# The 32x32 triangular inverse of a delta-rule kernel built from two 16x16 blocks on VectorE and a corner on TensorE

## The diff under test

The matrix is split in 16x16 blocks. The elimination runs for the two diagonal blocks together (a view with a block axis), 14 columns instead of 30. The result is transposed (`turned`), the first block is also transposed by itself (`top_rows`), and TensorE forms the corner in two products: the lower left part times the last block (slot 19), moved by ScalarE to `mid`, then the first block times `mid` (slot 21). VectorE adds the masked corner to `turned` and scales it into `inv_t`. `k0` of the next group moves from slots 21 and 22 to 22 and 23, the normed rows `x_n` move from `neg_b_gram` to `square`, and `norm_x` waits for another semaphore.

```diff
+B = C // 2
...
-        x_n = neg_b_gram[:].rearrange("p u j -> p (u j)").rearrange("p (s n) -> p s n", s=NT)
+        x_n = square[:].rearrange("p a b v -> p (a b v)").rearrange("p (s n) -> p s n", s=NT)
...
-        inv = sb("inv", [C, C])
-        outer = sb("outer", [16 * 16])
+        inv_flat = sb("inv", [2 * B * (C + 1)])
+        inv = inv_flat[:, 0:C * C].rearrange("p (i j) -> p i j", j=C)
+        inv_blocks = inv_flat[:].rearrange("p (b s) -> p b s", b=2)[:, :, 0:B * C].rearrange("p b (i j) -> p b i j", j=C)
+        outer = sb("outer", [2 * (B // 2) * (B // 2)])
+        turned = sb("turned", [Q4 * NC, C])
         inv_t = sb("inv_t", [Q4 * NC, C])
...
+        rows_and_mid = late_rows[:, 4]
+        top_rows = rows_and_mid[:, 0:Q4 * NC * B]
+        mid = rows_and_mid[:, Q4 * NC * B:2 * Q4 * NC * B]
...
-        f_rows = [f_sb] * (groups - 3) + [x_n, f_sb, x_in]
+        f_rows = [f_sb] * (groups - 3) + [neg_b_gram[:].rearrange("p u j -> p (u j)").rearrange("p (s n) -> p s n", s=NT), f_sb, x_in]
...
-                "x0 x1", "f1.1", "g1.0",
-                "g1.1 k0.0", "k0.1", "")
+                "x0 x1", "f1.1 e", "g1.0",
+                "g1.1 o", "k0.0", "k0.1")
...
+            def corner_tiles(dst, lhs, rhs_of):
+
+                for u in range(Q4 * NC):
+                    for h in range(H4):
+                        r = slice(C * h, C * h + C)
+                        m = lhs(r, u)
+                        last = pe.matmul(dst[C * h:C * h + m.shape[1], B * u:B * u + B], m, rhs_of(r, u), start=True, stop=True)
+                    if u % 8 == 7 and u < Q4 * NC - 1:
+                        yield last
+                yield last
+
+            def lower_times_last(g, body):
+                b = open_bank("e", body)
+                pe.wait_ge(inv_turned.sem, inv_turned.after(g, 1))
+                for last in corner_tiles(b, lambda r, u: neg_b_gram[r, u], lambda r, u: turned[r, u, B:]):
+                    yield
+                last.then_inc(mid_full.sem, 1)
+
+            def first_times_mid(g, body):
+                b = open_bank("o", body)
+                pe.wait_ge(inv_turned.sem, inv_turned.after(g, 2))
+                pe.wait_ge(mid_made.sem, mid_made.after(g, 1))
+                for last in corner_tiles(b, lambda r, u: top_rows[r, B * u:B * u + B], lambda r, u: mid[r, B * u:B * u + B]):
+                    yield
+                last.then_inc(corner_full.sem, 1)
...
-                    pe.wait_ge(invt_made.sem, invt_made.after(g, 2))
+                    pe.wait_ge(invt_made.sem, invt_made.after(g, 1))
...
+            def move_mid(g):
+                act.wait_ge(mid_full.sem, mid_full.after(g, 1))
+                act.activation(mid, bank[bank_no["e"]][:], ACT.Copy).then_inc(mid_made.sem, 1)
+
             def norm_x(g):
-                act.wait_ge(inv_begun.sem, inv_begun.after(back(g, 1), 1))
+                act.wait_ge(scales_made.sem, scales_made.after(back(g, 1), 7))
...
+                    if n == 20:
+                        move_mid(g0)
...
-                dve.wait_ge(xt_full.sem, xt_full.after(g, 2))
+                dve.wait_ge(mid_full.sem, mid_full.after(back(g, 1), 1))
...
             def begin_inverse(g):
 
                 dve.wait_ge(gram_masked.sem, gram_masked.after(g, Q4))
-                dve.wait_ge(invt_made.sem, invt_made.after(back(g, 1), 1))
-                dve.transpose(inv[:].rearrange("p i j -> p j i"),
+                dve.wait_ge(inv_turned.sem, inv_turned.after(back(g, 1), 2))
+                dve.transpose(inv.rearrange("p i j -> p j i"),
                               neg_b_gram[:].rearrange("p u j -> p j u")).then_inc(inv_begun.sem, 1)
 
                 dve.wait_ge(inv_begun.sem, inv_begun.after(g, 1))
-                dve.memset(inv[:].rearrange("p i j -> p (i j)")[:, 0:C * C:C + 1], 1.0).then_inc(inv_begun.sem, 1)
+                dve.memset(inv_flat[:, 0:C * C:C + 1], 1.0).then_inc(inv_begun.sem, 1)
+                dve.memset(inv[:, B:, 0:B], 0.0).then_inc(inv_begun.sem, 1)
 
             def eliminate(g, js):
 
                 s = inv_step
                 for j in js:
-                    n = C - 1 - j
-                    o = outer[:, 0:n * j].rearrange("p (i c) -> p i c", c=j)
+                    n = B - 1 - j
+                    o = outer[:, 0:2 * n * j].rearrange("p (b i c) -> p b i c", b=2, c=j)
                     if j == 1:
-                        dve.wait_ge(inv_begun.sem, inv_begun.after(g, 2))
+                        dve.wait_ge(inv_begun.sem, inv_begun.after(g, 3))
                     else:
                         dve.wait_ge(s.sem, s.after(g, 2 * j - 2))
-                    dve.tensor_tensor(o, inv[:, j + 1:, j:j + 1].broadcast_to([P, n, j]),
-                                      inv[:, j:j + 1, 0:j].broadcast_to([P, n, j]), ALU.mult).then_inc(s.sem, 1)
+                    dve.tensor_tensor(o, inv_blocks[:, :, j + 1:, j:j + 1].broadcast_to([P, 2, n, j]),
+                                      inv_blocks[:, :, j:j + 1, 0:j].broadcast_to([P, 2, n, j]), ALU.mult).then_inc(s.sem, 1)
                     yield
                     dve.wait_ge(s.sem, s.after(g, 2 * j - 1))
-                    dve.tensor_tensor(inv[:, j + 1:, 0:j], inv[:, j + 1:, 0:j], o, ALU.add).then_inc(s.sem, 1)
+                    dve.tensor_tensor(inv_blocks[:, :, j + 1:, 0:j], inv_blocks[:, :, j + 1:, 0:j], o, ALU.add).then_inc(s.sem, 1)
                     yield
 
             def turn_inverse(g):
-                dve.wait_ge(inv_step.sem, inv_step.after(g, 2 * (C - 2)))
-                dve.wait_ge(u_full.sem, u_full.after(back(g, 1), NC))
-                dve.transpose(inv_t[:].rearrange("p u i -> p i u"), inv[:]).then_inc(invt_made.sem, 1)
+                dve.wait_ge(inv_step.sem, inv_step.after(g, 2 * (B - 2)))
+                dve.wait_ge(invt_made.sem, invt_made.after(back(g, 1), 1))
+                dve.wait_ge(invt_rest.sem, invt_rest.after(back(g, 1), 1))
+                dve.transpose(turned[:].rearrange("p u i -> p i u"), inv).then_inc(inv_turned.sem, 1)
+                if g == 0:
+                    dve.wait_ge(lo_made["v"], 1)
+                dve.transpose(top_rows.rearrange("p (u j) -> p j u", j=B),
+                              inv.rearrange("p i j -> p j i")[:, 0:B]).then_inc(inv_turned.sem, 1)
+
+            def add_corner(g):
+                dve.wait_ge(corner_full.sem, corner_full.after(g, 1))
+                dve.scalar_tensor_tensor(turned[:, :, B:], bank[bank_no["o"]][:].rearrange("p (u i) -> p u i", i=B), upper_rows[:],
+                                         turned[:, :, B:], ALU.mult, ALU.add).then_inc(corner_added.sem, 1)
 
                 cs = slice(0, SCALED_FIRST)
-                by_chunk = inv_t[:].rearrange("p (q c) i -> p q c i", q=Q4)[:, :, cs]
-                dve.wait_ge(invt_made.sem, invt_made.after(g, 1))
-                dve.tensor_tensor(by_chunk, by_chunk, neg_b[parity(g)][:, :, cs][:, :, :, None].broadcast_to([P, Q4, SCALED_FIRST, C]),
+                dve.wait_ge(corner_added.sem, corner_added.after(g, 1))
+                dve.wait_ge(u_full.sem, u_full.after(back(g, 1), SCALED_FIRST))
+                dve.tensor_tensor(inv_t[:].rearrange("p (q c) i -> p q c i", q=Q4)[:, :, cs],
+                                  turned[:].rearrange("p (q c) i -> p q c i", q=Q4)[:, :, cs],
+                                  neg_b[parity(g)][:, :, cs][:, :, :, None].broadcast_to([P, Q4, SCALED_FIRST, C]),
                                   ALU.mult).then_inc(invt_made.sem, 1)
...
-                    if n >= 11:
-                        js = (1, 2, 3, 7, 10, 13, 16, 19, 21, 23, 25, 28, C - 1, C - 1)[n - 11:n - 9]
+                    if 11 <= n < 18:
+                        js = (1, 2, 3, 5, 7, 9, 12, B - 1)[n - 11:n - 9]
                         beside += (eliminate(g0, range(*js)),)
                     weave(*beside)
                     if n == 2 and g0 == 0:
@@ -1192,8 +1254,12 @@
                         make_beta(g0)
                     if n == 10:
                         turn_keys(g0)
+                    if n == 17:
+                        turn_inverse(g0)
                     if n == 20:
                         turn_values(g0)
+                    if n == 22:
+                        add_corner(g0)
...
-                if front:
-                    turn_inverse(g0)
...
-                pool.wait_ge(invt_made.sem, invt_made.after(g, 1))
+                pool.wait_ge(corner_added.sem, corner_added.after(g, 1))
+                pool.wait_ge(u_full.sem, u_full.after(back(g, 1), NC))
                 for q in range(Q4):
                     units = slice(NC * q + SCALED_FIRST, NC * q + NC)
-                    last = pool.tensor_tensor(inv_t[:, units], inv_t[:, units],
+                    last = pool.tensor_tensor(inv_t[:, units], turned[:, units],
```

More of the change, by code:

```diff
@@ L95, in build @@
         mask_rows = sb("mask_rows", [C])
+        upper_rows = sb("upper_rows", [1])
         minus_half = sb("minus_half", [Q4 * NC])
```

(32 more changed lines are left out.)

## What the kernel has to compute

```python
def attn(x):                       # B=8, T=2048, D=512, 16 heads of 32
    q = l2norm(silu(causal_conv1d(x @ Wq, cq_w, cq_b))) / sqrt(32)
    k = l2norm(silu(causal_conv1d(x @ Wk, ck_w, ck_b)))
    v = silu(causal_conv1d(x @ Wv, cv_w, cv_b))
    gate, beta = x @ Wg, sigmoid(x @ Wb)
    def step(S, qkvb):             # for every head, row after row
        err = (v_t - k_t @ S) * b_t
        S = S + outer(k_t, err)
        return S, q_t @ S
    o = rms_norm(scan(step, 0, (q, k, v, beta))) * nw * silu(gate)
    return o @ Wo
x = x + layernorm(attn(layernorm(x)))
x = x + layernorm(mx_quantised(layernorm(x)) @ mx_quantised(weight).T + bias)
```

## Baseline

| | |
|---|---|
| median of 3 timed runs | 748.89 us (748.08 to 749.3) |
| profiled execution | 751.83 us, span of its slowest core 750.0 us |
| PE busy | 581.5 us (78%) |
| PEld busy | 400.7 us (53%) |
| DVE busy | 588.2 us (78%) |
| ACT busy | 301.2 us (40%) |
| POOL busy | 358.0 us (48%) |
| chain that ended last | DVE 46%, PE 24%, issue 12%, POOL 11%, ACT 5% |

### Profiler output for the unedited kernel

How to read it: one execution, slowest core, us unless ns; L and a number is a source line. 1 busy time by engine, 2 the same in 40 slices (tenths; PEclk the granted TensorE clock), 3 DMA queues, 4 the chain that set the end, 5 groups by cost and what they waited for, 6 DMA issues and landing times.

```text
span 750.0 us, 32897 instructions; the slowest of 8 cores (740.4 to 750.0 us)
## 1 busy us (share of the span) xinstructions
PE 581.5 (78%) x14459; PEld 400.7 (53%) x14459; DVE 588.2 (78%) x1294; ACT 301.2 (40%) x741; POOL 358.0 (48%) x467
## 2 busy tenths in 40 slices
PE   1469349969996899889968996989698978589455
PEld 0345227657764775467536753676467644465122
DVE  2677995798889889998799888979797859833673
ACT  2356205433534372436333732464335533323232
POOL 3023431442563567355755676456755574522342
PEclk9978667856888899999979998999899998669786
DMA  6500000010001000000200001000100010001001
GB/s 196 185 1 2 29 0 3 32 59 4 3 3 59 3 4 5 30 4 4 59 30 3 5 33 56 3 4 5 57 3 4 3 58 4 3 3 60 29 28 56
DMA packets 10461, 21.29 MB, mean 28 GB/s; under 512 B 976, under 2 KB 976, under 8 KB 10320
## 3 DMA queue, kind: packets, MB, share of 16 engines
q1 hardware_dynamic: 10320, 19.20, 7.9%
HBM read 15.01 MB, written 4.19 MB: 26 GB/s over the span
## 4 chain that ended last, share of the span: by engine, by line
DVE 46%; PE 24%; issue 12%; POOL 11%; ACT 5%; DMA 1%; POOLq 0%; SPq 0%; DVEq 0%; ACTq 0%
DVE inv L1090 12%; DVE outer L1086 11%; DVE acc L999 7%; PE bank L496 4%; PE bank L497 3%; PE bank L498 3%; PE bank L607 2%; PE chain_ps L543 2%; DVE inv L1070 2%; PE bank L531 2%; PE bank L589 2%; DVE inv_t L1096 2%; POOL neg_b_gram L1350 1%; DVE w_part L951 1%; POOL v_tok L356 1%
## 5 line engine op out<-in xcount | busy, mean ns | idle before, releaser
L999 DVE SCALAR_TENSOR_TENSOR acc<-raw,params,acc 128x256 f32<-128x256 f32 x288 | 146.1, 562 | 19.3 <-ACT acc L708 19.3
L1090 DVE TENSOR_TENSOR inv<-inv,outer 128x30 f32<-128x30 f32 (+14 forms) x240 | 103.5, 431 | 7.6
L1086 DVE TENSOR_TENSOR outer<-inv 128x30 f32<-128x30 f32 (+14 forms) x240 | 88.6, 369 | 6.8
L607 PE MATMUL bank<-w_f,late_rows 128*128 128x512 f32 x128 | 72.0, 698 | 9.4 <-ACT gate L733 8.9
L589 PE MATMUL bank<-w_o,o_gated 128*128 128x512 f32 x128 | 65.2, 636 | 10.4 <-issue 10.4
L743 ACT ACTIVATE u_sb<-chain_ps 128x128 f32<-128x128 f32 x64 | 17.9, 280 | 120.3 <-PE chain_ps L543 120.1
L531 PE MATMUL bank<-kq 32*32 32x64 f32 x2048 | 57.8, 226 | 7.4 <-issue 7.3
L1364 POOL TENSOR_TENSOR o_rstd<-o_var,minus_half 128x16 f32<-128x16 f32 x16 | 48.3, 3033 | 28.4 <-DVE o_var L1112 28.4
L739 ACT ACTIVATE rhs<-chain_ps 128x128 f32<-128x128 f32 x64 | 17.8, 279 | 93.3 <-PE chain_ps L543 93.2
L531 PEld LDWEIGHTS bank<-kq 32*32 32x32 f32 x2048 | 36.4, 107 | 31.8 <-issue 31.3
L543 PE MATMUL chain_ps<-rhs,inv_t 32*32 32x32 f32 x2048 | 32.0, 202 | 25.4 <-DVE inv_t L1101 20.1
(11 more groups left out here) (178 smaller groups left out, 1660.6 us busy)
## 6 DMA issues: line engine op xcount, KB each, us to landing
x_in<-in_x_dram SPq DMA_DIRECT2D x8, 512.0 KB, 3.9
late_rows<-in_x_dram SPq DMA_DIRECT2D x7, 512.0 KB, 4.8
out_dram<-late_rows SPq DMA_DIRECT2D x12, 256.0 KB, 2.2
late_rows<-in_L_attn_Wk_dram SPq DMA_DIRECT2D x4, 256.0 KB, 5.6
late_rows<-in_L_attn_Wq_dram SPq DMA_DIRECT2D x4, 256.0 KB, 7.7
late_rows<-in_L_attn_Wv_dram SPq DMA_DIRECT2D x4, 256.0 KB, 8.4
late_rows<-in_L_attn_Wg_dram SPq DMA_DIRECT2D x4, 256.0 KB, 8.7
z_q<-in_L_ffn_weight_dram SPq DMA_DIRECT2D x2, 512.0 KB, 6.6
```

The lines of the kernel that those rows point to most:

```text
L607: last = pe.matmul(b[:], x_dt[:, kc, P * n:P * n + P], w_f[:, kc], start=(kc == 0), stop=(kc == Q4 - 1))
L999: dve.scalar_tensor_tensor(a[:, m], r[:, m, j:j + G], conv_w[:, t, 2 * half + m, j:j + 1], a[:, m], ALU.mult, ALU.add).then_inc(conv_made. ...
L1086: dve.tensor_tensor(o, inv[:, j + 1:, j:j + 1].broadcast_to([P, n, j]), inv[:, j:j + 1, 0:j].broadcast_to([P, n, j]), ALU.mult).then_inc(s ...
L1090: dve.tensor_tensor(inv[:, j + 1:, 0:j], inv[:, j + 1:, 0:j], o, ALU.add).then_inc(s.sem, 1)
```

## Expected

TensorE was taken to pace the steady bodies, with VectorE's elimination exposed only in the first. First body -12, six bodies -12 together, last front body -3: total -27, so 748.9 becomes 722 us, range 704 to 740.

## Timing with the edit

Slower: a run takes 11.1% more time than it did.

The changed kernel takes 832.0 us (828.25 to 835.88, 4 runs) against 748.94 us before: a ratio of 1.1111, 95% interval 1.1059 to 1.1163, 83 us slower. The forecast was 722 us.

The account below looks back on a forecast made before the run.

Parts of the forecast that it names:

- That elimination falls from 24.0 to about 7.7 us a group: VectorE's inverse: passes of 1,120 elements instead of 4,960 and 28 steps instead of 60, estimated at 7.7 us a group.
- Net -14 us of VectorE a group: VectorE's saving after about 2.5 us return for transpose, memset and corner addition; mostly off the path in later bodies.
- TensorE sets the pace in steady bodies: Steady bodies: TensorE, not VectorE, paces; it lost only 2.0 us a body to the inverse.
- the first body: The body with no recurrence beside the elimination, which is exposed there: 12 us saved of 16 us exposed.
- the price of the products: TensorE's two corner products of 256 instructions with 16 columns add 4 to 8 us a body, taken as 4.5.
- the clock: TensorE in the six bodies: going without the pauses keeps the clock up, about 1.5 us a body, an estimate.
- which waits go: TensorE's waits for state, inverse and gate go, about 5 us a body; state and gate put down to ScalarE at norm_x.
- The other side: Products cost the full 8 us in seven bodies, only 45 us come back, ending at 760 us; slower had chance 0.09.

Follow-up runs that it names:

- run 66: Not a follow-up run: "run" is a verb here; a product in the changed kernel could go through 66 to 231 records before its first pause.

## Review

### Why the prediction was wrong

The kernel became 83 us slower (748.94 to 832.0) where 27 us faster had been forecast. The main cause is the 256 tiny matmuls a body that the corner takes, each a pair of weight load and matmul in two passes, at two places in TensorE's program. With all of the change but 4 matmuls in each product the kernel took 712.63 us, so those matmuls cost 119 us. Added alone to the kernel before, on constants and without any wait, they made it 820.83 us. What makes them dear is that TensorE runs out of instructions: 128 records of them pass in 1.2 us, and the next 128 take 3.5 to 4 us to arrive. In the changed kernel this left 6.4 us a body of idle time that no engine releases.

**Right: VectorE.** That elimination falls from 24.0 to about 7.7 us a group: measured 53.9/8 = 6.7 us. Net -14 us of VectorE a group: measured (588.2 - 466.9)/8 = 15 us.

**Right: TensorE sets the pace in steady bodies.** (A body is counted here from the start of one group's inverse to the next, in the profiled executions.) VectorE's saving of 15 us a group was worth far less than that: without the products a body went from 76.2 to 71.0 us and the whole kernel gained 36 us. The forecast had the first body, where the elimination is exposed, 12 us shorter, and each of the next six 2 us shorter. Without the products the first body fell from 75.6 to 60.3 us and the next six from 76.3 to 72.8 us on the mean; with them the first took 76.6 us and the next six 88.3.

**Wrong, and decisive: the price of the products.** They were priced at 4.5 us a body by the busy time of the recurrence's small matmuls, 4.0 us for 256 records. Their own busy time was near that, 5.6 us. But busy time is not what they occupy: a body grew by 15.6 us from the products, 5.6 busy, 6.2 of more idle time and 3.8 of the other matmuls, which ran at a lower clock. The recurrence's matmuls, from which the price was taken, come 32 or 64 records at a time between large matmuls that run for microseconds. 256 in a row consume 128 records in 1.2 us, while the instruction packets beside them in the trace come one in 3.9 to 4.0 us, each of 16.4 KB, and nowhere closer than 3.2 us, and TensorE stood idle with no releaser at blocks of 128 records.

Three runs bear on this. The same matmuls added to the kernel before, eight at a time in 32 places of the body, cost 31 us in place of 72. The pauses did not go by this: over seven bodies they were 46.2 us, against 56.5 in two bursts and 15.6 with none added. The rest of the gain was 15.0 us less busy time, at a higher clock. With 64 columns moved by each in place of 16 the burst cost no more (815.85 against 820.83 us); its pauses were shorter, and the clock stayed up behind them. Cut in quarters but kept within the last third of the body, the products of the changed kernel took it to 822.87 us. Pauses fell there from 59.9 to 44.4 us, but TensorE's waits for VectorE's transpose rose from 5.3 to 25.5 us.

The room for such instructions was small from the start. Before, 12,058 records in 533.4 us are a block of 128 every 5.7 us; after, 15,642 in 606.3 us are one every 5.0 us, closer to the supply's 3.5 to 4 us on the mean, and far above its pace in the stretch of the products.

**Wrong: the clock.** It was to be kept up, worth 1.5 us a body, a size that was worked out from no row. Without the products it did rise, from 0.88 to 0.92 over the seven bodies; with them it fell to 0.84, and the other matmuls took 3.8 us longer a body than without products. That the pauses pull it down was not tested by itself. The rows fit it: in one body of the runs that added matmuls on constants it was 0.73 and 0.52 behind pauses of 2.2 and 2.8 us, and 1.00 behind pauses of 1.0 and 1.5 us.

**Wrong: which waits go.** TensorE's waits for the state and the gate were put down to ScalarE standing at `norm_x` until the inverse has begun. They stayed: over the seven bodies 14.2 and 8.8 us in the kernel after, 13.5 and 9.1 without products, in place of 11.7 and 8.2 before. In the trace after, ScalarE stood 7.94 us at the last activation of the values, for VectorE's convolution (line 1048), ahead of the state's move; in that body it is VectorE's work, not `norm_x`, that holds it. Only TensorE's wait for the inverse went, as forecast.

**The other side was named but undersized.** It priced the products at a full 8 us a body and ended at 760 us. They took 15.6 us a body, because again only their execution was counted.

The products are worth 119 us in the changed kernel, and their like 72 us when added to the kernel before. Of the 47 us between, 36 are what the rest of the change gained once the products were gone. A likely reading, not shown by a run, is that the added matmuls partly filled time in which TensorE waited anyway. In the kernel before with the bursts its waits for other engines fell from 69.7 to 44.4 us over seven bodies, the one for the inverse from 15.8 to 3.2. The last 11 us stay open; the two products' own waits are in them, 5.3 us of it in the first body.

### What to carry to other kernels

Price a run of tiny matmuls by its instructions as well as by its busy time: count the records in the stretch, and compare them with the pace at which instruction packets arrive in the trace. A body that is already dense in small matmuls has little room for more, and cutting a burst into pieces helped much only when they were spread over the whole body (31 us against 72 us here, but 823 against 832 us when confined to a third of it). Even then most of the pauses stayed. Moving work off an engine that is not the pace onto the one that is needs the full price there, pauses and clock included.

### What the runs showed of the hardware

- Instruction packets held 16.4 KB (2.41 MB in 147) and came no closer than 3.2 us in any trace, 3.9 to 4.0 us apart in the products shown. TensorE started again 2.7 to 2.9 us behind the start of one, and pauses stood at blocks of 128 matmul records with their weight loads. In the kernel after a product could run 66 to 231 records before its first pause, depending on what stood ahead.
- The rate inside a burst was 9.2 to 9.8 ns a record at 16 columns (2.06 us for 224, 2.23 us for 228) and 15 ns at 64 (3.43 us for 228), and the burst went on at the same time after its start with either (4.45 and 4.43 us).
- Idle pauses of 2 to 3 us were followed by stretches at a lower granted clock: 0.71 of full from 439.6 to 445.4 us, behind a pause of 2.27 us, and 0.79 from 451.7 to 458 us, behind one of 2.54 us, so that part of each ran at 1.2 GHz. In the kernel before with the matmuls of 64 columns added, it was 1.00 behind pauses of 1.00 and 1.50 us. In the kernel after:

```profile
434.90:439.60 4.70, 2.42 (x267) 2.31 (x268) 0.52 (x1) 0.60 (x1) 4.70 (x4) 1.00 0.02 3
439.60:445.40 5.80, 5.80 (x166) 4.71 (x154) 0.00 (x0) 1.32 (x4) 0.20 (x1) 0.71 0.03 6
445.40:451.70 6.30, 2.58 (x263) 2.32 (x265) 0.00 (x0) 0.00 (x0) 0.00 (x0) 0.93 0.01 3
451.70:458.00 6.30, 6.30 (x199) 5.06 (x191) 2.72 (x6) 1.93 (x6) 4.46 (x12) 0.79 0.02 5
```
